# One block for opening and layers, half b's query clamp on GpSimd, half a's residual sums in its centring product, and new orders

**Profile.** How to read it: one execution, slowest core, us unless ns; L and a number is a source line. 1 busy time by engine, 2 the same in 40 slices (tenths; PEclk the granted TensorE clock), 3 DMA queues, 4 the chain that set the end, 5 groups by cost and what they waited for, 6 DMA issues and landing times.

```text
span 598.5 us, 7367 instructions; the slowest of 8 cores (595.9 to 598.5 us)
## 1 busy us (share of the span) xinstructions
PE 546.4 (91%) x1922; PEld 351.7 (59%) x1922; DVE 499.5 (83%) x1297; ACT 519.2 (87%) x795; POOL 78.1 (13%) x148
## 2 busy tenths in 40 slices
PE   1799888999989999899998999989999899999993
PEld 0587344774547745477465774657645576456872
DVE  4799778996699958999589995899958999589952
ACT  3589889899998999979999899988999889997674
POOL 2400104001050010400103001030011300113000
PEclk9999999999999999999999999999999999999998
DMA  5370003101014010410004100051000500030000
GB/s 172 85 241 16 20 1 100 43 0 35 1 50 122 1 35 2 108 60 4 32 1 119 49 15 21 1 133 36 16 19 2 135 34 0 1 120 18 2 1 10
DMA packets 16378, 27.79 MB, mean 46 GB/s; under 512 B 2320, under 2 KB 5840, under 8 KB 16080
## 3 DMA queue, kind: packets, MB, share of 16 engines
q1 hardware_dynamic: 15616, 26.39, 15.0%
q10 hardware_dynamic: 720, 0.93, 0.5%
HBM read 27.14 MB, written 0.16 MB: 46 GB/s over the span
## 4 chain that ended last, share of the span: by engine, by line
DVE 41%; PE 32%; issue 13%; ACT 10%; DVEq 0%; ACTq 0%
PE bank L707 13%; DVE phi_k L1000 9%; DVE query L1021 7%; DVE phi_k L1009 6%; DVE query L1015 4%; ACT L805 3%; PE bank L681 2%; PE bank L756 2%; ACT query L845 2%; PE bank L685 2%; PE bank L682 2%; PE bank L767 2%; PE bank L750 2%; DVE state L1149 2%; PE bank L746 1%
## 5 line engine op out<-in xcount | busy, mean ns | idle before, releaser
L707 PE MATMUL bank<-query,wo_scaled 128*128 128x512 f32 (+1 forms) x240 | 107.6, 584 | 3.9 <-issue 1.9
L818 ACT ACTIVATE phi_k<-bank,bias_k_steps 128x512 int32<-128x512 f32 x128 | 87.4, 692 | 26.9 <-PE bank L685 26.5
L805 ACT ACT_TABLE_LOAD x76 | 97.5, 1283 | 1.3
L1000 DVE SCALAR_TENSOR_TENSOR phi_k<-bank,bias_k,phi_k 128x512 f32<-128x512 f32 x128 | 93.8, 745 | 2.7 <-ACT phi_k L818 2.7
L825 ACT ACTIVATE query<-bank,table_f 128x512 f32<-128x512 f32 (+1 forms) x120 | 79.1, 674 | 13.0 <-PE bank L685 12.4
L1021 DVE SCALAR_TENSOR_TENSOR query<-bank,bias_q,query 128x512 f32<-128x512 f32 (+1 forms) x120 | 85.6, 727 | 0.2
L1009 DVE CUSTOM_DVE_ANT_0 phi_k<-phi_k,bank 128x512 f32<-128x512 f32 x128 | 84.8, 682 | 0.0
L707 PEld LDWEIGHTS bank<-query,wo_scaled 128*128 128x128 f32 x240 | 44.1, 190 | 52.6 <-issue 38.0
L845 ACT ACTIVATE query<-query,half_ln_c 128x512 f32<-128x512 f32 (+1 forms) x120 | 74.3, 695 | 0.4 <-DVE half_ln_c L1036 0.3
L830 ACT ACTIVATE query<-query 128x512 f32<-128x512 f32 (+1 forms) x120 | 70.3, 615 | 1.9 <-DVE query L1021 1.8
L681 PE MATMUL bank<-state_h,wk_h 128*128 128x512 f32 x128 | 52.9, 413 | 11.2 <-DVE state_h L1168 6.1
(11 more groups left out here) (176 smaller groups left out, 964.6 us busy)
## 6 DMA issues: line engine op xcount, KB each, us to landing
raw_k<-in_wqkv SPq DMA_DIRECT2D x16, 256.0 KB, 6.2
raw_q<-in_wqkv SPq DMA_DIRECT2D x16, 256.0 KB, 7.5
wo<-in_wo SPq DMA_DIRECT2D x16, 256.0 KB, 2.9
raw_v<-in_wqkv SPq DMA_DIRECT2D x14, 256.0 KB, 6.9
w<-in_w SPq DMA_DIRECT2D x1, 2176.0 KB, 14.3
ff<-in_ff SPq DMA_DIRECT2D x8, 256.0 KB, 6.7
spread<-weight_columns SPq DMA_DIRECT2D x10, 192.0 KB, 4.9
up<-in_ff SPq DMA_DIRECT2D x7, 256.0 KB, 3.1
```

The costliest lines, as they stand in the source:

```text
L707: pe.matmul(bank_of(kind, 0, h)[:, 0:n], wg[:, b, :], query[u % RING_Q][:, 0:n], start=(b == 0), stop=(b == CB - 1)).then_inc(out_done[h], 1)
L805: sc.preload_act_table_set(name)
L818: sc.activation(phi_k[u % RING_K][:, :].bitcast(I32), bank_of("k", b, h)[:, :], ACT.Exp, scale=1.0 / K_STEPS, bias=bias_k_steps[:, layer, ...
L1000: v.scalar_tensor_tensor(out=place, in0=bank_of("k", b, h)[:, :], scalar=bias_k1[:, layer, b:b + 1], in1=place.bitcast(I32), op0=ALU.add, ...
```

**Timings so far.**

- time, median of 3: 600.31 us (600.23 to 601.48)
- profiled execution: its time, span of the slowest core: 600.22 us, 598.5 us
- busy: TensorE, VectorE, ScalarE, GpSimd: 546.4, 499.5, 519.2, 78.1 us
- table loads of ScalarE: 76, 97.5 us
- 253 to 328 us (one cycle of a layer), busy: TensorE, VectorE, ScalarE, GpSimd: 71.85, 65.50, 69.25, 9.43 us
- 553 us to the end, 46 us, busy: the same: 34.89, 27.89, 27.85, 0.00 us

**Task.**

```python
xn = layernorm(x)
for i in range(8):                                  # s starts as xn; 16 heads of 64
    Q = elu(s @ Wq[i] + bq[i]) + 1
    K = elu(s @ Wk[i] + bk[i]) + 1
    V = s @ Wv[i] + bv[i]
    KV, sumK = sum_tokens(K * V), sum_tokens(K)
    att = Q * KV / (Q * sumK + 1e-6)
    y = gelu(att @ Wo[i] + bo[i])
    m = layernorm(y + s) * ln1_s[i] + ln1_b[i]
    h = gelu(gelu(m @ W1[i] + b1[i]) @ W2[i] + b2[i])
    s = layernorm(h + m) * ln2_s[i] + ln2_b[i]
g = silu(experts(xn))        # softmax gate, 4 of 32 experts from 4 of 8 groups, one shared expert
out = x + s * g
```

**Change tried.** The two blocks become one. The input is laid out by partition on the host, x and xn lie in the room of the expert weights, and the late part of the opening's steps is put between the first steps of layer 0. TensorE runs 14 small matmuls into an idle bank around the transposes. The logits are computed with the constant of layer 0. GpSimd takes `curve_q` of half b in layers 0 to 6 and of half a in the last layer. For half a, `pre1` and `pre2` multiply the centring matrix with the two parts of the state (of the layer's middle) into the bank ahead of time, and the centring product of y is added to them, so that `sum1_a` and `sum2_a` are gone. The query ring is 22 tiles deep, 20 before. All orders and banks are new.

```diff
-            RING_K, RING_Q = 7, 20
+            RING_K, RING_Q = 7, 22
+            WARM = (10, 4)
+            SUM_IN_BANK = (True, False)
             POOL_ORDER = """
-                split_v:1- split_u- wsum split_v:0
+                curve_q:4_b- curve_q:5_b- curve_q:6_b- curve_q:7_b- wsum- split_v:0- split_u- split_v:1- curve_q:0_b
+                curve_q:1_b curve_q:2_b curve_q:3_b
             """.split()
@@ GpSimd
+                    if kind == "curve_q":
+                        u = unit(layer, h, b)
+                        pool.wait_ge(exp_q_done, u + 1)
+                        place = query[u % RING_Q][:, 0:N]
+                        pool.tensor_scalar(place.bitcast(I32), place, 1.0, Q_STEPS, ALU.min, ALU.mult)\
+                            .then_inc(curve_done[h], 1)
@@ TensorE
+                def keep_busy(times):
+                    for _ in range(times):
+                        pe.matmul(idle_ps[:, 0:P], average[:, :], average[:, :], start=True, stop=True)
+                keep_busy(WARM[0])
...
+                    elif kind in ("pre1", "pre2"):
...
+                        pe.matmul(o, centre_r[:, :], upper[:, at], start=True, stop=False)
...
+                        ins = pe.matmul(o, centre_r[:, :], lower[:, at], start=False, stop=False)
...
+                            pe.wait_ge(((gelu_y, gelu_down) if SUM_IN_BANK[h] else sum_done)[k][h], layer + 1)
+                            pe.matmul(o, centre[:, :], y[:, at], start=fresh, stop=True).then_inc(centred[k][h], 1)
@@ ScalarE
+                    elif kind in ("square1", "square2") and layer == LAST:
+                        use(EXP_LN)
@@ VectorE, ScalarE: late part of the opening, between steps of layer 0
+                late_opening = {3: (split_query_weights, 1), 6: (state_lower_part, 1)}
+                late_opening = {2: (state_copy, 0), 3: (own_copy,), 4: (upper_value_weights, 1), 6: (state_copy, 1)}
@@ PE_ORDER, middle to end
-                out:0_a out:1_a out:2_a pair_spread:1 pair_up:2- out:3_a out:0_b out:4_a out:5_a out:6_a out:7_a const
-                out:1_b out:2_b out:3_b centre1_a out:4_b var1_a out:5_b out:6_b out:7_b pair_up:0 up:0_a up:1_a up:2_a
-                centre1_b up:3_a pair_up:1 var1_b down:0_a down:1_a
+                v:3_b v:4_b v:5_b v:6_b pre1_a pair_up:2- v:7_b out:0_a pair_spread:1 out:1_a out:2_a out:3_a out:4_a
+                out:5_a out:6_a out:7_a const out:0_b out:1_b centre1_a out:2_b out:3_b var1_a out:4_b out:5_b out:6_b
+                out:7_b pair_up:0 up:0_a up:1_a up:2_a centre1_b up:3_a pre2_a down:0_a var1_b down:1_a down:2_a down:3_a
+                pair_up:1 centre2_a up:0_b up:1_b up:2_b up:3_b
```

More of the change, by code:

```diff
@@ L108, in recurrent_attention_gated_by_experts @@
         columns = nc.dram_tensor("weight_columns", [EXPERTS, OWN], F32, kind="Internal").ap()
+        x = w13[:, 0:TB // 2, :, :].rearrange("p a m k -> p (a m) k")
+        xn = w13[:, TB // 2:TB, :, :].rearrange("p a m k -> p (a m) k")
+        gw, gb = sb("gw", [P, EXPERTS]), sb("gb", [P, EXPERTS])
+        most = sb("most", [P, OB])
+        parts, moments = sb("parts", [P, TB, 6]), sb("moments", [P, TB, 2])
+        var, ln_var_x, rstd, corr = (sb(n, [P, TB]) for n in ("var", "ln_var_x", "rstd", "corr"))
+        x_in = [sem(f"x_loaded{k}") for k in range(2)]
+        gate_in, table_f_in, table_g_in = (sem(f"{n}_loaded") for n in ("gate_weights", "table_f", "table_g"))
+        consts, opened = sem("constants_ready"), sem("vector_opening_steps")
+        ln_x_ready, root_ready, upper_ready, copied = (sem(n) for n in (
+            "ln_of_input_variance", "rstd_guess", "state_upper_copied", "state_copied"))
+        turned, x_own_kept, logits_ready = (sem(n) for n in ("transposed", "x_own_kept", "logits_ready"))
+        mark = {}
         w13_in, w2_in, b_in = sem("w13_loaded"), sem("w2_loaded"), sem("expert_biases_loaded")
@@ L129, in recurrent_attention_gated_by_experts @@
         with ExitStack() as c:
[L130 to L251, removed]
@@ L322, in _ @@
-            @block.tensor
-            def _(pe):
-                pe.wait_ge(consts, 10)
-                for h in range(2):
-                    for b in range(TB // 2):
-                        pe.wait_ge(dve, mark[f"normed{h * TB // 2 + b}"])
-                        ins = pe.transpose(turn_ps[h][:, b * P:(b + 1) * P], xn[:, h * TB // 2 + b, :], ident[:, :])
-                    ins.then_inc(turned, 1)
-                pe.wait_ge(gate_in, 32)
-                pe.wait_ge(state_ready, 1)
-                for b in range(OB):
-                    ins = pe.matmul(small_ps[:, b * EXPERTS:(b + 1) * EXPERTS], state[:, b * P:(b + 1) * P], gw[:, :],
-                                    start=True, stop=True)
-                ins.then_inc(logits_ready, 1)
@@ new lines, in recurrent_attention_gated_by_experts @@
+                phi_k:2_a curve_q:1_a kv:1_a norm2_b- phi_q:1_a state_hi_b- curve_q:2_a state_lo_b- kv:2_a curve_q:3_a
+                phi_q:2_a phi_q:3_a curve_q:4_a phi_k:3_a phi_k:4_a phi_q:4_a curve_q:5_a phi_k:5_a phi_q:5_a phi_k:6_a
+                kv:3_a phi_k:7_a curve_q:6_a curve_q:7_a kv:4_a phi_k:0_b phi_q:6_a phi_q:7_a phi_k:1_b kv:5_a phi_q:0_b
+                phi_k:2_b phi_k:3_b phi_k:4_b sums:0 phi_q:1_b kv:6_a phi_q:2_b kv:7_a phi_q:3_b phi_k:5_b kv:0_b phi_q:4_b
+                phi_k:6_b phi_k:7_b sums:1 kv:1_b half:0 kv:2_b kv:3_b half:1 mean:0 kv:4_b kv:5_b scale_wo:0 kv:6_b kv:7_b
@@ L481, in recurrent_attention_gated_by_experts @@
-                sums:1 phi_q:6_a phi_q:7_a kv:6_b kv:7_b mean:1 half:1 scale_wo:1 bias_y sum1_a norm1_a mid_hi_a mid_lo_a
-                gate sum2_a norm2_a
+                state_hi_b- kv:2_a state_lo_b- phi_k:4_a kv:3_a kv:4_a phi_k:5_a phi_k:6_a phi_q:0_a phi_k:7_a kv:5_a
+                phi_q:1_a phi_q:2_a phi_k:0_b phi_k:1_b phi_q:3_a phi_k:2_b phi_q:4_a phi_k:3_b kv:6_a phi_q:5_a sums:0
+                kv:7_a phi_k:4_b half:0 phi_q:6_a phi_k:5_b kv:0_b pair_weigh:0 phi_k:6_b kv:1_b kv:2_b kv:3_b mean:0
@@ L483, in recurrent_attention_gated_by_experts @@
+                phi_k:7_b kv:4_b sums:1 phi_q:7_a scale_wo:0 kv:5_b half:1 kv:6_b kv:7_b mean:1 scale_wo:1 bias_y norm1_a
+                mid_hi_a mid_lo_a gate norm2_a
             """.split()
             POOL_ORDER = """
-                split_v:1- split_u- wsum split_v:0
+                curve_q:4_b- curve_q:5_b- curve_q:6_b- curve_q:7_b- wsum- split_v:0- split_u- split_v:1- curve_q:0_b
+                curve_q:1_b curve_q:2_b curve_q:3_b
             """.split()
             POOL_LAST = """
-                split_v:1- split_u- ones:0_a ones:1_a ones:2_a ones:3_a ones:4_a ones:5_a ones:6_a ones:7_a
+                curve_q:4_b- curve_q:5_b- curve_q:6_b- curve_q:7_b- wsum- split_v:0- split_u- split_v:1- curve_l:0_a
@@ L564, in bank_number @@
                     return BANK[(kind, b % PER_LAYER, None)]
+                if kind in ("centre1", "centre2") and SUM_IN_BANK[h]:
+                    return BANK[("pre" + kind[-1], None, h)]
                 if kind == "turn_weights":
@@ L577, in recurrent_attention_gated_by_experts @@
                     continue
+                if kind in ("centre1", "centre2") and SUM_IN_BANK[h]:
+                    continue
                 bank = bank_number(kind, b, h)
@@ L580, in recurrent_attention_gated_by_experts @@
                 last_in[bank] = fill
+                if before[fill] is None:
+                    bank_opened_by[bank] = fill
+            *_, TURN_A, TURN_B = bank_opened_by
+            turn_ps = [banks[TURN_A], banks[TURN_B]]
+            idle_ps = turn_ps[1]
+            const_bank = bank_number("const", None, None)
+            logits_ps = banks[const_bank][:, P:P + OB * EXPERTS]
+            LOGIT_STEPS = 5
             def wait_bank(pe, fill):
                 if before[fill] is None:
+                    bank = bank_number(fill[0], fill[3], fill[2])
+                    if bank in (TURN_A, TURN_B):
+                        h = (TURN_A, TURN_B).index(bank)
+                        pe.wait_ge(copied, h + 2)
+                        pe.wait_ge(opened, mark[f"state_lower{h}"])
                     return
@@ L594, in wait_bank @@
                     pe.wait_ge(bias_done, layer + 1)
+                    if layer == 0:
+                        pe.wait_ge(routed, 1)
                 elif kind == "up":
@@ L626, in load_spread @@
                                      over(rows, 0, [P // 2, pairs.stop - first, OWN])).then_inc(spread_in, 16)
+                for k in range(2):
+                    sp.dma_start(x[:, k * TB // 2:(k + 1) * TB // 2, :], x_tokens[:, k * TB // 2:(k + 1) * TB // 2, :])\
+                        .then_inc(x_in[k], 16)
+                for m in (1, 0, 2):
+                    for g in range(2):
+                        load_projection(sp, 0, m, g)
+                sp.dma_start(table_g[:, :, :], t["table_g"]).then_inc(table_g_in, 16)
+                load_up(sp, 0)
```

(171 more changed lines are left out.)

690 lines of the change are left out of this document (342 added, 348 removed), and 8 rows, old and new, of the table BANK_STEPS.

**Forecast.** No engine waits long: ScalarE idles 5.75 us of a 75 us cycle, mostly awaiting TensorE banks freed through VectorE, which fills most of the chain. Layers 10.5 + opening 5.5 + tail 3.5 = 19.5 us, so 581 us, range 571 to 594 us.

**Outcome.** The kernel now needs 4.0% more time.

The changed kernel takes 624.33 and 624.87 us beside 600.31 us (ratio 1.040, interval 1.037 to 1.043).

A forecast was written before the change was run, and what follows sets the result against it.

The forecast's parts named there:

- The rival that the prediction named: Layers: clamp slow on GpSimd, VectorE's clamps stretch, half b's logarithms late, 4 us a layer, about 619 us; chance of slower 0.10.
- Layers: Seven layers: of 5 us taken from VectorE, 1.5 us a layer reach the end, 10.5 us in all.
- VectorE's relief: Each layer: VectorE loses eight of sixteen clamps, 3.4 us, and the two sums of half a, 1.6 us.
- Opening: Before the first projection: 4.5 us go with the block border, warmed TensorE and plainer load of x add about 1 us: 5.5 us.
- Tail: End, only half a left: both sums, 0.5 us each, and the table load hidden twice, 3.5 us in all.
- The early table load: Last layer: load moves ahead of the square, into its 1.37 us wait for the centring product, hiding 1.28 us, twice.

**Why the prediction was wrong.**

**The main cause.** The kernel became 24 us slower (ratio 1.040), where 19.5 us less were forecast, because one small step of VectorE, the weighing of the first expert pair (0.42 us), had come to stand ahead of half a's second norm. There it waits for the load of the routing weights, and SyncE, whose queue is in order, issues that load only after GpSimd's split of the up weights, which VectorE itself releases four steps earlier. VectorE stood still for 37.8 us in five layers, and TensorE for 34.8 us behind it. With that one step moved some 12 us later, and all else as in the changed kernel, the time is 585.89 us (ratio 0.977 against 1.040): 0.063 of 600 us, 38 us, for one step. The same step put into that place in the old kernel costs 49 us (651.7 against 602.2 us). With the step left in its place and the load issued ahead of the wait for the up weights, the wait was gone as well, and the time 595.5 to 601.6 us, with the granted clock at 0.81 in the dense parts of the layers.

**The failed step of the prediction** is that it gave the new orders of steps no term at all. It added up what VectorE, ScalarE and TensorE would do less or more in the layers, the opening and the tail, and had nothing for an operation that now asks for a transfer sooner. The diff and the trace before held what was needed. In the trace before, VectorE lets the split start at 315.19 us, half a's second norm runs at 317.43 us, and SyncE issues the load at 320.55 us:

```profile
315.19 0.68 DVE L1180 CAST up_h<-up 128x512 fp32r<-128x512 f32 x1
...
317.43 0.73 DVE L1149 SCALAR_TENSOR_TENSOR state<-bank,table_g,y 128x512 f32<-128x512 f32 x1
```

```profile
320.55 1.22 SPq L625 DMA_DIRECT2D spread<-weight_columns  x2
```

So a step that needs the load could not stand ahead of the norm without a wait.

**How the 38 us are made up.** With 30 small matmuls that keep TensorE busy in each hole the wait stays (37.6 us) and the kernel takes 617.9 us, ratio 1.029 against 1.040, or about 7 us less. That part is the half clock at which TensorE came back: granted 0.50 from 250 to 255 us, 0.66 in the next 5 us, projections 0.43 us apart and 0.23 us later on. The share is rather a little more than 7 us, as in the one hole that was read the small matmuls held the first projection back by some 0.5 us. The rest, 31 us, is put down to the waiting itself. The Trainium skill, "TensorE: Matmul & The Clock Gate", Part 1 ("What's actually happening"), says that the throttled state is the default and that activity releases it; the trace agrees, with 0.50 after a stretch in which TensorE was busy 0.52 of 5 us, and 1.00 where the small matmuls filled it.

**The rival that the prediction named**, a clamp slow on GpSimd that delays half b's logarithms and stretches VectorE's own clamps, to 619 us, came near the measured time and is not what happened. The clamp is slow there, 1.92 us against 0.42 us, but GpSimd waited 177.5 us for work, VectorE's remaining clamps took 0.42 us as before, and with the clamps put back on VectorE the kernel was slower: 642.9 us with the stall and 605.9 us without it, against 624.3 to 624.9 us and 585.9 us, the latter with the weighing moved later. By the ratios (1.068 against 1.040, and 1.005 against 0.977) the clamps on VectorE cost 17 us each time, though the kernels with them ran on a chip whose granted clock fell to 0.81 in places, and in the second pair the place of the load differs too. With the load issued early in both, on that one chip, they cost 8.6 us by the medians and some 16 us by the spans of the faster die. How much of that is the clamp and how much is VectorE's order, made for a kernel without these clamps and given them directly ahead of their readers, was not separated. Without the stall and without the clamp on GpSimd the rest of the change, opening and tail included, brought nothing on that chip: the ratio is 1.005 (1.003 to 1.007).

**The sum, term by term**, in the kernel whose only difference from the changed one is the moved step (span 584.0 us, before 598.5 us, 14.5 us less, where 19.5 us were forecast):

- Layers, forecast 1.5 us each: a cycle between two loads of `wo` is 73.0 us (204.00 to 277.02 us) against 74.3 us (208.72 to 283.02 us), so 1.3 us; what opening and tail leave of the 14.5 us is 9.8 us, where 10.5 us were forecast for seven layers. The forecast of how little of VectorE's relief reaches the end was close: from 253 to 328 us ScalarE is busy 69.9 of 75 us with ten table loads, and TensorE 73.0.
- Opening, forecast 5.5 us: 2.1 us at the first load of `wo` after the opening (55.81 against 57.90 us), and 3.8 us in the changed kernel itself (54.13 us). In the changed kernel the first projection does start 7.6 us sooner, at 13.30 against 20.94 us, but 5.8 us later the first value product has waited 2.86 us for its weights from GpSimd. TensorE is also at half speed there in spite of its warm-up matmuls: its granted clock is 0.50 from 10 to 15 us, and behind the wait projections stand 0.43 us apart until 22.7 us, while in the kernel before the clock was 1.00 from 19 to 24 us. The step that failed here took the start of the first product for the end of the opening.
- Tail, forecast 3.5 us: from the first gelu of the last layer to the end it is 17.0 us (567.04 to 584.0 us) against 19.6 us (578.88 to 598.5 us), 2.6 us less; in the changed kernel 18.9 us, since ScalarE waited 2.05 us there for the experts' product. From that gelu to the logarithm of the variance it was 3.55 us and is 3.02 us. The early table load of 1.28 us is longer than the 0.86 us centring product, so the load is now on the path where the sum and the wait were; 0.5 us are won each time and not 1.75 us, which makes 1 us of the 3.5 us. Another 1.4 us of the 2.6 us are in a term that the forecast did not have: the store of the result landed 3.3 us after its issue on the slowest core of the kernel before and 1.9 us after it here. Before, it took 3.1 to 3.3 us on three cores and 1.9 us on the other five; here it took 1.9 to 2.1 us on all eight. Why was not tried.

The terms of the work were therefore of the right sign. The kernel without the misplaced step gains three quarters of the forecast, 1.4 us of it by luck, through the shorter store, and lies in the range of 571 to 594 us. The kernel that was to be predicted does not, and that is the miss.

**What to carry to other kernels.**

When an order of steps changes, list for every moved step the transfer that it needs, and hold the time at which that transfer is issued in the old trace against the time of the steps behind the new place; on an in-order engine a step of 0.42 us costs its whole wait, here 6.7 to 9.1 us in each of five layers, and 7 us more over the kernel for TensorE's clock. A queue of loads in order passes on waits as an engine does: what its next entry waits for is part of the load's start. A result on the slow side of a mixed change is no verdict on its largest part: the clamp on GpSimd looked like the culprit by its 106 us, and with it back on VectorE the kernel was slower, by 9 to 17 us.

**What the runs showed of the hardware that was not expected.**

- The clamp of 128x512 floats to int32 takes 1.92 us on GpSimd in all 56 places (1.916 to 1.931 us), 4.6 times VectorE's 0.42 us; a sum of 128x512 floats with two inputs takes 1.27 us on the same GpSimd. The Trainium skill, "GPSIMD Engine Reference", section 4.1, calls operations of one input roughly line-rate there; for this one with its two scalar steps and its conversion the measurement differs, and decides.
- With early loads, all eight cores ran part of their dense stretches at a granted clock of 0.81, which is neither of TensorE's two levels, with TensorE busy 5.00 of 5 us. On one die it was 10 to 15 us in each of the first seven layers, on the other less, and the first die's cores spanned 592.0 to 593.8 us where the other's took 584.0 to 588.0 us. The Trainium skill, "TensorE: Matmul & The Clock Gate", under "Seeing it yourself", tells of a limiter at 13/16 of the clock once three cores of a die run dense matmuls; 0.81 agrees with it. But the kernel with the step moved later, as dense, ran on another chip with TensorE busy 494 of the 510 us from 50 to 560 us on all eight cores at 1.00; there the measurement differs, and decides. From 35 to 40 us all eight cores were at 0.81 in each of the four kernels that ran on the first of these chips, one of them the old kernel with one step moved, and at 1.00 in the other four profiles, that of the old kernel among them. So the kernel alone does not decide it; what sets the chips apart was not tried.
